# Operand pieces of 512 columns in rings of five, and a seventh slot of W with another order of loads

### What does this kernel compute?

```python
B, L, D, F = (1024, 2, 1024, 4096)
f = jax.nn.relu(jnp.einsum('bld,ldf->bf', x, W_enc) + b_enc)
x_hat = jnp.einsum('bf,lfd->bld', f, W_dec) + b_dec
```

### What does the change do?

- Parts are made in pieces of 512 columns (one K tile of 128 rows) instead of chunks of 1024, and the rings hold five pieces instead of three chunks. TensorE runs the three terms piece by piece; in the last piece of a product it goes bank by bank. The special path for the first product falls away.
- W gets a seventh slot. Of the next outer step, W's blocks 11, 12 and 22 are loaded at position 0 (22 was loaded at position 3), and W's block 21 at position 3 (it was loaded at position 4, after A's block 22).
- The negations and the loads of second terms follow that order: W's 22 comes at position 2, and at position 5 the queue has W's 21, then the store of A's 21, then A's 22.
- The inner sums of A and W are spread: at positions 0 to 3 one sum stands after the second piece and one after the fourth.

```diff
 PAIRS = NT // 2
 
-A_SLOTS, W_SLOTS, RING = 6, 6, 3
+A_SLOTS, W_SLOTS, RING = 6, 7, 5
 
 WARM_UP = 20
 
...
         now = {"11": now["spare"], "21": now["21"], "12": now["G"], "22": now["11"], "G": now["22"], "spare": now["12"]}
-    now = {"11": 0, "21": 1, "12": 2, "22": 3, "spare0": 4, "spare1": 5}
+    now = {"11": 0, "21": 1, "12": 2, "22": 3, "spare0": 4, "spare1": 5, "spare2": 6}
     for u in range(OUTERS):
         w.append(now)
-        now = {"11": now["spare0"], "12": now["spare1"], "22": now["12"], "21": now["11"], "spare0": now["22"], "spare1": now["21"]}
+        now = {"11": now["spare0"], "12": now["spare1"], "22": now["spare2"], "21": now["12"],
+               "spare0": now["11"], "spare1": now["21"], "spare2": now["22"]}
     return a, w
 
...
 
-NEG_AT = {(0, "11"): (-1, 2), (1, "11"): (-1, 3), (1, "12"): (-1, 4), (0, "21"): (-1, 7),
-          (0, "12"): (-1, 8), (1, "22"): (-1, 9), (0, "22"): (-1, 10), (1, "21"): (-1, 11)}
-
-NEG_ORDER = sorted(((u + NEG_AT[side, b][0]) * 2 * POSITIONS + NEG_AT[side, b][1] + (u == 1 and 2 < NEG_AT[side, b][1] < 5), list(NEG_AT).index((side, b)), u, side, b)
+NEG_AT = {(0, "11"): (-1, 2), (1, "11"): (-1, 3), (1, "12"): (-1, 4), (1, "22"): (-1, 5),
+          (0, "21"): (-1, 7), (0, "12"): (-1, 8), (1, "21"): (-1, 9), (0, "22"): (-1, 10)}
+
+NEG_ORDER = sorted(((u + NEG_AT[side, b][0]) * 2 * POSITIONS + NEG_AT[side, b][1] + (u == 1 and 2 < NEG_AT[side, b][1] < 6), list(NEG_AT).index((side, b)), u, side, b)
                    for u in range(OUTERS) for side, b in NEG_AT if recipe(u, side)[1][1])
 NEG_COUNT = {(u, side, b): i + 1 for i, (_, _, u, side, b) in enumerate(NEG_ORDER)}
 
...
         w_raw = sb("w_raw", [P, W_SLOTS, COLS])
-        a_hi = sb("a_hi", [P, RING, HALF], f32r)
-        a_lo = sb("a_lo", [P, RING, HALF], f32r)
-        w_hi = sb("w_hi", [P, RING, HALF], f32r)
-        w_lo = sb("w_lo", [P, RING, HALF], f32r)
+        a_hi = sb("a_hi", [P, RING, N], f32r)
+        a_lo = sb("a_lo", [P, RING, N], f32r)
+        w_hi = sb("w_hi", [P, RING, N], f32r)
+        w_lo = sb("w_lo", [P, RING, N], f32r)
         quarter = [sb(f"quarter{b}", [P, 4, NT * N]) for b in range(2)]
         warm = sb("warm", [P, N], f32r)
...
@@ -422,29 +420,28 @@
                 v = u + 1
                 if pos == 0:
                     if u >= 1 and v < OUTERS:
-                        sp.wait_ge(a_split, chunks(u - 1, 6))
-                        sp.wait_ge(w_split, chunks(u - 1, 6))
+                        sp.wait_ge(a_split, pieces(u - 1, 6))
+                        sp.wait_ge(w_split, pieces(u - 1, 6))
                     load(v, 0, "11")
                     load(v, 1, "11")
                     load(v, 1, "12")
+                    load(v, 1, "22")
                 if pos == 3 and v < OUTERS:
                     sp.wait_ge(a_summed, SUMS_EACH * u + S4)
-                    sp.wait_ge(a_split, chunks(u, 2))
+                    sp.wait_ge(a_split, pieces(u, 2))
                     load(v, 0, "21")
-                    sp.wait_ge(a_split, chunks(u, 3))
+                    sp.wait_ge(a_split, pieces(u, 3))
                     load(v, 0, "12")
-                    sp.wait_ge(w_split, chunks(u, 3))
-                    load(v, 1, "22")
+                    sp.wait_ge(w_split, pieces(u, 3))
+                    load(v, 1, "21")
                 if pos == 4 and v < OUTERS:
-                    sp.wait_ge(a_split, chunks(u, 4))
+                    sp.wait_ge(a_split, pieces(u, 4))
                     load(v, 0, "22")
-                    sp.wait_ge(w_split, chunks(u, 4))
-                    load(v, 1, "21")
                 for job in OUTPUT_AT.get(step - 1, []):
                     if job[1] in (FINISH, STORE, SPILL):
                         store(*job)
                 if step == PRODUCTS - 5:
-                    sp.wait_ge(a_split, chunks(OUTERS - 2, 6))
+                    sp.wait_ge(a_split, pieces(OUTERS - 2, 6))
                     wait_stored(sp, UNDER[OUTERS - 1, "12", LAST_BLOCK[1]][0], LAST_BLOCK[1], UNDER[OUTERS - 1, "12", LAST_BLOCK[1]][1])
                     sp.dma_start(tail()[0], tail()[1]).then_inc(tail_loaded, 16)
             store_tail(sp, 0)
...
@@ -501,6 +498,7 @@
                     add_term(v, 1, "11")
                 if pos == 2:
                     add_term(v, 1, "12")
+                    add_term(v, 1, "22")
                 if pos == 3:
                     keep(v, 0, "11")
                     keep(v, 1, "11")
@@ -508,17 +506,16 @@
                 if pos == 4:
                     add_term(v, 0, "12")
                     keep(v, 1, "12")
+                    keep(v, 1, "22")
                 if pos == 5:
-                    add_term(v, 1, "22")
-                    add_term(v, 0, "22")
                     add_term(v, 1, "21")
                     keep(v, 0, "21")
+                    add_term(v, 0, "22")
                 if pos == 6:
                     keep(v, 0, "12")
-                    keep(v, 1, "22")
                 if pos == 0 and u > 0:
+                    keep(u, 1, "21")
                     keep(u, 0, "22")
-                    keep(u, 1, "21")
                 for w, sub in SPILLED_AT.get(step, []):
                     add_spilled(w, sub)
...
-            def make_hi(q, c):
+            def make_hi(q, k):
                 u, pos = divmod(q, POSITIONS)
-                t = 2 * q + c
+                t = KT * q + k
                 r = t % RING
-                cols = slice(c * HALF, (c + 1) * HALF)
+                cols = slice(k * N, (k + 1) * N)
                 if t >= RING:
                     act.wait_ge(tiles_done, tile_done(t - RING, NT - 1))
-                if c == 0:
+                if q == 0 and k < KT - 1:
+                    act.wait_ge(piece_loaded[0][k], 16)
+                elif q == 0 or k == 0:
                     wait_operand_a(u, pos)
                 act.activation(a_hi[:, r, :], slot(0, u, A_OF[pos])[:, cols], ACT.Copy).then_inc(a_hi_made, 1)
-                if c == 0:
+                if q == 0 and k < KT - 1:
+                    act.wait_ge(piece_loaded[1][k], 16)
+                elif q == 0 or k == 0:
                     wait_operand_w(u, pos)
                 act.activation(w_hi[:, r, :], slot(1, u, W_OF[pos])[:, cols], ACT.Copy).then_inc(w_hi_made, 1)
-
-            def make_hi_first(c):
-
-                for h in range(KT // 2):
-                    k = c * (KT // 2) + h
-                    at, cols = slice(h * N, (h + 1) * N), slice(k * N, (k + 1) * N)
-                    for side, hi, made in ((0, a_hi, a_hi_made), (1, w_hi, w_hi_made)):
-                        act.wait_ge(piece_loaded[side][k] if k < KT - 1 else loaded[side][0], 16)
-                        act.activation(hi[:, c, at], raw[side][:, 0, cols], ACT.Copy).then_inc(made if h else piece_hi[side], 1)
 
             def evacuate(q):
 
...
                 u, pos = divmod(q, POSITIONS)
-                t = 2 * q + c
+                t = KT * q + k
                 r = t % RING
-                cols = slice(c * HALF, (c + 1) * HALF)
+                cols = slice(k * N, (k + 1) * N)
                 dve.wait_ge(a_hi_made, t + 1)
                 dve.tensor_tensor(a_lo[:, r, :], slot(0, u, A_OF[pos])[:, cols], a_hi[:, r, :].bitcast(f32), ALU.subtract).then_inc(a_split, 1)
-
-            def make_lo_w(q, c):
-                u, pos = divmod(q, POSITIONS)
-                t = 2 * q + c
-                r = t % RING
-                cols = slice(c * HALF, (c + 1) * HALF)
                 dve.wait_ge(w_hi_made, t + 1)
                 dve.tensor_tensor(w_lo[:, r, :], slot(1, u, W_OF[pos])[:, cols], w_hi[:, r, :].bitcast(f32), ALU.subtract).then_inc(w_split, 1)
-
-            def make_lo_first(c):
...
 
-            def sum_a(u, pos):
-                a11, a12, a21 = (slot(0, u, b) for b in ("11", "12", "21"))
-                made = SUMS_EACH * u
-                if pos == 0 and u > 0:
+            def s1(u):
+                a11, a21 = slot(0, u, "11"), slot(0, u, "21")
+                wait_kept(dve, 0, u, "11")
+                dve.wait_ge(a_summed, SUMS_EACH * u + S2)
+                dve.wait_ge(a_split, pieces(u, 1))
+                dve.tensor_tensor(a11, a21, a11, ALU.add).then_inc(a_summed, 1)
+
+            def s4(u):
+                a12, a21 = slot(0, u, "12"), slot(0, u, "21")
+                wait_kept(dve, 0, u, "12")
+                dve.tensor_tensor(a12, a12, a21, ALU.subtract).then_inc(a_summed, 1)
+
+            def t3(u):
+                b12, b22 = slot(1, u, "12"), slot(1, u, "22")
+                wait_loaded(dve, 1, u, "12")
+                wait_loaded(dve, 1, u, "22")
+                wait_kept(dve, 1, u, "12")
+                dve.tensor_tensor(b12, b22, b12, ALU.subtract).then_inc(w_summed, 1)
+
+            def t2(u):
+                b11, b12 = slot(1, u, "11"), slot(1, u, "12")
+                wait_kept(dve, 1, u, "11")
+                dve.wait_ge(w_summed, SUMS_EACH * u + T3)
```

(169 more changed lines are left out.)

15 lines of the change are left out of this document (6 added, 9 removed).

### What does the profiler show before the change?

The page is one execution under the profiler, slowest core; times in us unless marked ns, Lnnn a source line. Parts: engine busy times, 40 slices in busy tenths (PEclk is TensorE's granted clock), DMA queues, the critical chain, the costliest instruction groups (busy, mean ns, idle before and its releaser), DMA issues.

```text
span 2164.7 us, 23245 instructions
## 1 busy us (share of the span) xinstructions
PE 2146.5 (99%) x9428; PEld 1773.8 (82%) x9428; DVE 1777.8 (82%) x1344; ACT 1112.2 (51%) x1113; POOL 174.3 (8%) x227
## 2 busy tenths in 40 slices
PE   9999999999999999999999999999999999999999
PEld 7878888888888888888887888888888888788887
DVE  7589789888877988898876788889888778888987
ACT  5545554555754355554584455556536544344442
POOL 0101101100000000000010010011001111101100
PEclk9999999999999999999999999999999999999999
DMA  9958997996955667764799799787958989989873
GB/s 303 328 209 249 325 289 202 296 344 203 303 193 212 216 193 235 189 200 163 250 294 303 276 269 322 240 222 199 258 203 242 287 247 291 303 234 232 220 190 78
DMA packets 74410, 531.07 MB, mean 245 GB/s; under 512 B 8512, under 2 KB 8512, under 8 KB 10048
## 3 DMA queue, kind: packets, MB, share of 16 engines
q0 software_dynamic: 32112, 233.85, 46.0%
q1 hardware_dynamic: 41040, 294.14, 34.7%
q10 hardware_dynamic: 1152, 1.60, 0.2%
HBM read 370.17 MB, written 159.38 MB: 245 GB/s over the span
## 4 chain that ended last, share of the span: by engine, by line
PE 87%; DMA 6%; DVE 4%; issue 2%; ACT 1%; SPq 0%; POOL 0%; DVEq 0%; POOLq 0%; ACTq 0%
PE ps L805 43%; PE ps L822 15%; PE ps L823 15%; PE ps L824 15%; DMA f_sum<-a_raw 1%; DMA x_sum<-a_raw 1%; DMA w_raw<-w_dec 1%; DVE w_lo L642 1%; DMA w_raw<-w_enc 1%; DVE a_lo L634 1%; DVE quarter L726 1%; DMA a_raw<-f_raw 1%; DMA a_raw<-xT 1%; DMA a_raw<-f_sum 0%; ACT a_raw L599 0%
## 5 line engine op out<-in xcount | busy, mean ns | idle before, releaser
L554 ACT ACTIVATE a_hi<-a_raw 128x1024 fp32r<-128x1024 f32 x390 | 412.8, 1058 | 759.7 <-PE ps L805 394.9
L634 DVE TENSOR_TENSOR a_lo<-a_raw,a_hi 128x1024 fp32r<-128x1024 f32 x390 | 475.1, 1218 | 298.0 <-ACT a_hi L554 297.9
L822 PE MATMUL ps<-a_hi,w_hi 128*128 128x512 f32 x1560 | 608.5, 390 | 6.5 <-DVE w_lo L642 6.3
L823 PE MATMUL ps<-a_lo,w_hi 128*128 128x512 f32 x1560 | 608.2, 390 | 0.0
L824 PE MATMUL ps<-a_hi,w_lo 128*128 128x512 f32 x1560 | 608.0, 390 | 0.0
L642 DVE TENSOR_TENSOR w_lo<-w_raw,w_hi 128x1024 fp32r<-128x1024 f32 x390 | 474.7, 1217 | 26.4 <-ACT w_hi L557 26.4
L557 ACT ACTIVATE w_hi<-w_raw 128x1024 fp32r<-128x1024 f32 x390 | 408.4, 1047 | 144.9 <-DVE w_raw L701 65.2
L726 DVE TENSOR_TENSOR quarter<-ps,quarter 128x1024 f32<-128x1024 f32 x326 | 386.8, 1216 | 39.2 <-PE ps L824 39.2
L805 PE MATMUL ps<-a_hi,w_hi 128*128 128x512 f32 x1560 | 387.4, 391 | 6.8 <-issue 6.8
L805 PE MATMUL ps<-a_lo,w_hi 128*128 128x512 f32 x1560 | 386.5, 390 | 0.0
L805 PE MATMUL ps<-a_hi,w_lo 128*128 128x512 f32 x1560 | 385.3, 389 | 0.0
(11 more groups left out here) (37 smaller groups left out, 713.7 us busy)
## 6 DMA issues: line engine op xcount, KB each, us to landing
w_raw<-w_dec SPq DMA_DIRECT2D x40, 1024.0 KB, 14.0
w_raw<-w_enc SPq DMA_DIRECT2D x39, 1024.0 KB, 13.7
w_raw<-w_enc POOLq DMA_DIRECT2D x32, 1024.0 KB, 12.1
w_sum<-w_raw POOLq DMA_DIRECT2D x32, 1024.0 KB, 16.6
w_raw<-w_sum SPq DMA_DIRECT2D x32, 1024.0 KB, 10.4
f_raw<-quarter SPq DMA_DIRECT2D x32, 1024.0 KB, 13.0
a_raw<-f_raw SPq DMA_DIRECT2D x32, 1024.0 KB, 9.9
a_raw<-f_raw POOLq DMA_DIRECT2D x32, 1024.0 KB, 13.7
```

Source lines behind the costliest of these rows:

```text
L554: act.activation(a_hi[:, r, :], slot(0, u, A_OF[pos])[:, cols], ACT.Copy).then_inc(a_hi_made, 1)
L634: dve.tensor_tensor(a_lo[:, r, :], slot(0, u, A_OF[pos])[:, cols], a_hi[:, r, :].bitcast(f32), ALU.subtract).then_inc(a_split, 1)
L822: pe.matmul(bank, w_hi[:, r, w], a_hi[:, r, x], start=False, stop=False, skip_group_check=True)
L823: pe.matmul(bank, w_hi[:, r, w], a_lo[:, r, x], start=False, stop=False, skip_group_check=True)
```

### How long did it take before?

| | |
|---|---|
| time, median of 3 runs | 2165.98 us (2164.86 to 2166.58) |
| profiled execution: its time, span | 2166.51 us, 2164.7 us |
| TensorE matmul (PE) | busy 2146.5 us, 99% of the span, 9428 matmuls |
| VectorE (DVE) | 1777.8 us, 82% |
| ScalarE (ACT) | 1112.2 us, 51% |
| data moved by DMA | 531.07 MB, mean 245 GB/s |
| ScalarE's `a_hi` copies, 128 x 1024 | 390, mean 1058 ns, idle before them 759.7 us, mostly for TensorE |
| VectorE's `a_lo` subtractions, 128 x 1024 | 390, mean 1218 ns, idle before them 298.0 us, for ScalarE's `a_hi` |
| one product on TensorE, undisturbed | 10.88 us (two chunks of 24 matmuls of 5.44 us) |

### Faster or slower?

Change in run time: +0.48%.

The changed kernel took 2175.61 us (median of 6 runs, 2174.88 to 2180.68) against 2165.12 us for the kernel before on the same chip (2164.33 to 2166.58). The ratio is 1.0048, 95% interval 1.0037 to 1.0058: 10.5 us slower. The profiled execution was the slowest of the six (2180.68 us, span 2177.5 us), so its trace shows somewhat more loss than the median.

A forecast was written before the change was run, and what follows sets the result against it. TensorE was taken to bound the kernel; about 6 us from the last three stretches and about 1 us at the start gave 2166 - 7 = 2159 us, range 2151 to 2168.

The forecast's parts named there:

- TensorE bounds the kernel: Whole kernel: TensorE is busy 2146.5 of 2164.7 us, its matmuls unchanged; only standing time or low clock can change.
- The four stretches that the prediction named: TensorE idle 3.58 us in 15:45, 1.83 in 105:150, 3.94 in 1100:1200, 3.28 in 1800:1900, plus some low clock.
- about 6 of 11 us in the three later stretches: In 105:150, 1100:1200 and 1800:1900, transfers starting up to 10.9 us sooner win back about 6 of 11 us.
- the transfer named in the chain: Store of a kept sum that A's second sum needs: issued at 80.00 us, landed 26.18 us later.
- about 1 us comes back at the start: At the start, the shorter first piece's 512-column copy and subtraction end sooner, winning about 1 us.
- 1560 subtractions of 512 columns stay hidden: On VectorE, replacing 780 of 1024 columns adds at most 126 us; busy 1904 us, 88%, it stays under TensorE.
- B22's early megabyte: In stretches with full DMA engines it delays another transfer: 3.6 us idle, 3.3 us clock, giving 2173 us; slower 0.13.

### Why was the prediction wrong: the early store and load of W's block 22 go ahead of the blocks that the next products wait for?

**Main cause.** In the stretches where a new outer step begins while the DMA engines are full (share 1.02 in 50:100), the megabytes queued ahead of the next operands set when they land. The change issued two 1 MB transfers of W's block 22 (B22) before them: the store of this block of an outer sum that is kept for later, at about 66 us instead of 86.93, behind A's second term, and the load for the following outer step, at about 82 us. A's block 22 then got its second term at 109.6 us. The inner sum S2 waits for it, and two pieces' subtractions stand behind S2 on VectorE, so TensorE stood 6.12, 4.95 and 4.98 us and then ran for a while at half clock. With that store alone back at its old place A's block landed at 104.3 us and the changed kernel took 2161.96 us instead of 2175.61; with the load alone held back in two outer steps, 2169.49 us; with slots and order as before, small pieces kept, 2161.71 us; with the seventh slot and B22 alone moved early in that kernel (load, negation, second term and store), 2173.89 us. The early load, negation and second term and the rest of the new order are still there in the kernel of 2161.96 us, so together they cost next to nothing without the early store.

**That TensorE bounds the kernel and only its stalls and its clock can move: right.** It was busy 2151.1 us after and 2146.5 before, and matmuls missing from five windows (12.7 us) account for the 12.8 us between the spans. The four stretches that the prediction named hold 12.6 of the 18.2 us of idle time before; most of the rest lies in the first 15 us (1.5) and behind 2130 us (3.5).

**That the new order gives back about 6 of 11 us in the three later stretches: wrong, and the step that failed.** Instead of giving time back, the stretches 100:150, 1100:1200 and 1850:1900 lost 6.1, 2.0 and 1.6 us more than before, and 1900:1950, which had lost nothing, 4.8 us. The prediction looked at W's 21 and the store of A's 21, which were to start up to 10.9 us sooner. W's 21 did (its second term was issued at 69.97 us instead of 79.46), the store much less (77.73 instead of 80.00 us). But it took the wait from the transfer named in the chain and assumed that an earlier start there ends the wait. The queue is a shared resource: the second term of A's 22 was issued at 78.27 us instead of 72.04, behind a store that waits for A's 21, and the early store of B22 had been put ahead of it. Moving A's 22 back to the front of the changed kernel's queue gave 2177.56 us: W's 21 then landed last, at about 104.4 us, and TensorE stood 5.75 us.

The Trainium skill, DMA: Bandwidth & Descriptors, section Queues, rings and completion order, says that each DMA engine takes turns between the rings that have work and takes descriptors of one ring in order. By that rule both kinds of delay are possible, and the runs agree: putting the store, which is ahead in the same GpSimd queue, back gave 13.7 us, and holding back the load, in SyncE's queue beside it, in two of 28 outer steps gave 6.1 us.

**That about 1 us comes back at the start through the shorter pieces: right.** With the small pieces and the old order the wait at the start of the third product fell from 3.58 to 3.37 us, and the first 50 us hold 4 matmuls more, 0.9 us. With the new order as well the wait is 2.85 us and they hold 8 more, 1.8 us; so the order gave something there, which the prediction had put at nothing.

**That 1560 subtractions of 512 columns stay hidden: right.** At most 126 us more of VectorE were forecast, and 57.1 us were measured, idle time left. With the old order the small pieces made the kernel 4.2 us faster than before.

**That B22's early megabyte could crowd full DMA engines and give 2173 us: right in the main, but taken for unlikely.** It was named as the strongest way to the other side, with 0.13 for slower, and it is what happened, at 2175.61 us. It spoke of one megabyte and did not name the store, which the change also moves ahead and without which nearly all of the loss is gone. It was priced as one more stall of 6.9 us with nothing won, which comes near the measured time only in sum: in fact the small pieces won 4.2 us, four stretches lost, and the first of them 6.1 us beyond what it had lost before.

**Not foreseen: where S2 stands decides what a late block costs.** With S2 behind the fourth piece instead of the second, the changed kernel took 2160.75 us, 14.9 us less, although A's block 22 landed only about 1.3 us sooner. TensorE had the two pieces, 5.44 us of work, and the clock did not fall. In the old order, where the block comes in time, the same swap gained 2.2 us. So the loss of the changed kernel has two necessary parts: the crowding that makes the block late, and work that was due standing behind the wait. Either one removed brings it to 2161 to 2162 us. This holds for its order of transfers: with A's 22 ahead of W's 21, and with B22 alone early, TensorE stood 5 to 6 us three times for W's 21, which is an operand itself and which no sum stands before.

**What stays open.** The load was held back in only two of the outer steps, and how idle time and half clock share the 13.7 and 6.1 us was not separated, nor was the new wait at 1927 us tried by itself; with the store later the idle time in 1900:1950 is 1.40 us.

### What carries over to other kernels?

When DMA engines are full, list every transfer that an edit puts ahead of the next operands, stores and prefetches for a later stage too, and move those whose result nobody needs soon behind them: one 1 MB store, made in 8 of 28 outer steps and moved back by two positions in the queue, was worth 13.7 us. In an engine's program, put an operation that may wait for a transfer behind the work that is already due; this swap alone was worth 14.9 us. A transfer that is last in the chain is not by itself the cause: with the start of the late block's second term moved ahead, another block became last, and the time stayed (2177.56 against 2175.61 us).

### What did the runs show of the hardware?

- TensorE's clock: after it stood 6.12 us the granted clock was 0.50 in the next 3.4 us, that is 1.2 instead of 2.4 GHz. The Trainium skill, TensorE: Matmul & The Clock Gate, section HAM oscillation — how this bites in real kernels, describes such a fall after idle gaps; the trace agrees. The length of the gap alone does not decide: after 1.88 us, with S2 behind the last piece, the clock stayed at 1.00, while after 1.80 us, with the store of B22 put back, it was 0.57 over the next 2.7 us. What else decides was not tried. The windows of the second case:

```profile
100.00:107.30 7.30, 5.55 (x25) 4.27 (x23) 2.90 (x3) 0.79 (x2) 0.53 (x1) 1.00 1.00 378
107.30:110.00 2.70, 2.65 (x7) 2.13 (x8) 2.70 (x4) 0.12 (x1) 0.00 (x0) 0.57 1.01 425
```

- A subtraction of 512 columns has a record of 692 ns and one of 1024 a record of 1218 ns, but consecutive ones of 512 start 0.60 us apart in the changed kernel's timeline (98.00, 98.61, 99.21): neighbouring records overlap. Doubling their number therefore cost VectorE less than the means say: the records of all subtractions add up to 129.3 us more (955.3 to 1084.6 us), and its busy time grew 57.1 us.
- The accumulating loads of 1 MB that TensorE had to wait for, in the chains given above, took 26.9 to 31.6 us from issue to landing, while the median of such loads issued from GpSimd in 48:112 of the changed kernel was 20.2 us for A and 20.5 us for W. For the second term of A's 22 it was 31.32 us in the changed kernel, 28.62 with the load of B22 held back and 26.89 with its store put back.
